# Tap weights in 32x32 tiles over two PSUM banks, with one bank shared by y, the offset convolution and h

## The chip, the cores and the metric

The kernel runs on one Trainium2 chip, on all 8 of its NeuronCores at once. The cores don't talk to each other: core c computes one half of the output channels of one of the four images. The metric is the device time in microseconds of the slowest core.

## The reference

The input x is [4, 128, 128, 128] (image, channel, row, column). The first layer changes only the last 32x32 patch of each image, by up to four rounds of a small attention, stopped by a statistical test. The second layer is where most of the time goes:

```
xd   = relu(group_norm(conv1x1(x, w1)))          # 32 channels
off  = conv3x3(xd, w_off)                         # 18 channels: (dy, dx) for each of 9 taps
out1 = deform_conv(xd, off, w_def)                # each tap reads xd at a bilinear position
out  = relu(group_norm(conv1x1(out1 + xd, w3))) + x
```

For each output pixel and each of the nine taps k, the deformable convolution reads xd at (row + ky + dy, column + kx + dx) with bilinear weights, and multiplies the 32 sampled channels by the 32x32 matrix of that tap.

## The kernel before

Phase 1 (lines before 735) streams x, runs the attention on the patch, computes xd before its normalisation, and ends with the statistics. Phase 2 is the deformable convolution with everything around it. Phase 4 scales, adds the residual and stores; it is written into the end of phase 2 for the usual case.

**Tiling of phase 2.** The image is cut into 8 chunks of 16 rows. In a chunk the 128 columns are cut into four windows q = 0 to 3 of 28 columns, and a rest of 16 columns. Window q lives on partitions 32q to 32q+31. A tile of 512 columns holds 448 regular pixels (16 rows x 28) and 64 of the rest (4 rows x 16). Along these 512 columns the work is in four blocks: three of 6, 5 and 5 rows (168, 140 and 140 columns), and the rest (64). `BLOCKS` lists them, `PAIRS` groups them by two, and `TURN` says by how many quarters of the partitions a block's output is turned against its input.

**One tap** s = 9t + k (chunk t, tap k) goes through these stages. TensorE's `offsets(s)` spreads the offsets to the windows: one matmul to bank `ps_d` (x distances), one to bank `ps_y` (y distances), each of 512 columns of bf16 with 128x128 weights. ScalarE's `distance(s)` copies `ps_d` to `away`; its `fall(s)` copies `ps_y` twice, to `ydown` and `ady`, and then signals `y_ready`. VectorE's `triangle` makes `hat` of `away`, GpSimd's `positive` makes `hatp`, and VectorE's three `weigh` make three of the `planes`. ps_d and ps_y are single banks, so the matmul of tap s to ps_d waits for `away_ready` of tap s-1, and that to ps_y for `y_ready` of tap s-1.

**One set** u = 3t + ky is the three taps of one kernel row. `sample(n)`, for step n = 2u + pair, multiplies transposed strips of xd by the planes and fills two banks of `ps_v`, in 32x32 tiles; the interleaved matmuls of the pair's two blocks go to eight different tiles of the array. In `sample` a block of 6 rows passes 6 x 28 x 3 x 3 = 1512 columns through each of its four tiles, one of 5 rows 1260. ScalarE's `keep(n)` copies the two banks to `vs`. Then `add_taps(n)` multiplies `vs` by the tap matrices, and sums into bank `ps_sum`. Its weights `wbd` are 128x128 with the 32x32 tap matrix four times on a (turned) block diagonal; per step it has two blocks x three kx = 6 matmuls, which are 12 records in the trace, since every fp32 matmul shows as two passes.

**Once per chunk.** `fill(("conv", 0), t)` on TensorE computes the offsets of chunk t, of the tile `shifted` (three copies of xd rows, shifted by one column each), into bank `ps_side`: 4 column tiles at a time, 3 rows ky. ScalarE's `drain` copies it to `x36`. GpSimd's `cut(t, 0..3)` splits x36 into three bf16 parts. The DMA queue of SyncE then places these parts (`place_cuts(t)`, 8 DMAs) for `offsets` of chunk t. `add_up(t)` on VectorE adds xd to ps_sum; `fill(("h", 0/1), t)` multiplies by w3 into ps_side, and ScalarE's `drain` copies this in 6 activations to `h_all`.

**The order of the work.** Each engine has its order written out by hand:

- TensorE runs steps n = 0 to 47. In step n it issues `offsets` of the first tap of `taps_at(n)` (for even n these are two taps, 3n/2+4 and 3n/2+5; for odd n the one tap 3(n-1)/2+6), then `add_taps(n-2)`, then the fills of `uses(n)`, then the second tap's `offsets`, then `sample(n)`. Before step 0 it has issued the taps 0 to 3.
- `uses(n)` puts the convolution of chunk t at step `CONV_STEP(t)` = 6(t-1)-2, but not below 0, and the two h fills of chunk t at steps 6t+8 and 6t+9.
- ScalarE in step n: `distance` and `fall` of the first tap, `keep(n-1)`, the drains, then the second tap.
- GpSimd goes through the taps; after `positive` of tap `SEEN(t)` = 9(t-1)+2 (3 for t = 1) it does cut stages 0 and 1 of chunk t, and after the next tap the stages 2 and 3.
- SyncE's queue, in a loop over t: `place_cuts(t+1)`, which waits for the last cut of chunk t+1; then `load_shifted(t+2)`, 3 DMAs that fill `shifted` for the convolution of chunk t+2; then `load_strips(t+2)`, 8 DMAs; then two loads of x. The convolution of chunk t+2 waits for the 3 DMAs:

```
sp.wait_ge(cut_step, CUTS * (t + 1))            # place_cuts(t),    line 844
...
sp.wait_ge(side_filled, number("conv", 0, t - 1))   # load_shifted(t)
...
for t in range(LAST):
    place_cuts(t + 1)
    if t + 2 <= LAST:
        load_shifted(t + 2)
        load_strips(t + 2)
```

Of the kernel before, what the change touches and what calls it, by code (L numbers as in the profile page):

```python
# [70 lines left out]
TURN = (0, 1, 0, 1)  # L71
# [3 lines left out]
CONV_STEP = lambda t: max(0, 2 * K * (t - 1) - 2)  # L75
H_STEP = 2 * K + 2
# [56 lines left out]
def phase1(nc, a, patch, xdp, xst, gn, h_all, first, last):  # L133
# [6 lines left out]
    with ExitStack() as ctx:  # L140
# [64 lines left out]
        wbd, sel2, w36, pxd, pyd, shifted, xw = first  # L205
# [60 lines left out]
        with nc.Block() as block:  # L266
# [29 lines left out]
            def _(pool):  # L296
# [24 lines left out]
                for dst, src in ((fixed, a["fixed"]), (sel32, a["sel"]), (w36[:, :, :], a["w36"]), (wbd[:, :, :, :], a["wbd"])):  # L321
                    pool.dma_start(dst, src).then_inc(first_loaded, 16)
# [410 lines left out]
def phase2(nc, patch, xdp, xst, gn, h_all, hstat, flag, xres, xres_ready, xown, out, out_stored, first, last):  # L733
# [6 lines left out]
    with ExitStack() as ctx:  # L740
        sb = lambda n, s, d=F32: ctx.enter_context(nc.sbuf_tensor(n, s, d))
        sem = lambda n: ctx.enter_context(nc.semaphore(n))
        wbd, sel2, w36, pxd, pyd, shifted, xw = first
# [11 lines left out]
        vs = sb("vs", [C, K * BANK])  # L755
# [41 lines left out]
        LAST_USES = [use for n in range(STEPS, STEPS + 2 * K) for use in uses(n) if use[0][0] == "h" and use[1] <= LAST]  # L797
# [20 lines left out]
        with nc.Block() as block:  # L818
# [113 lines left out]
            def _(act):  # L932
                def drain(use):
# [7 lines left out]
                    else:  # L941
                        for m in range(2):
                            q, half = 2 * n + m, slice(OWN * m, OWN * m + OWN)
                            source = ps_side[half, 0:MAIN].rearrange("p (r x) -> p r x", x=STRIDE)
                            for ph in range(2):
# [69 lines left out]
            def _(pe):  # L1015
                def fill(use):
                    (kind, n), t = use
                    at_least(pe, side_drained, NUMBER[use] - 1)
# [580 lines left out]
```

## Time and profile before

| | us |
|---|---|
| median of three runs | 493.84 (492.71 to 495.32) |
| the profiled execution | 493.92 |
| its span on the slowest core, core 1 | 492.3 |
| the other cores | 481.0 to 490.6 |
| TensorE busy | 393.9 (80%) |
| VectorE busy | 321.1 (65%) |
| ScalarE busy | 229.6 (47%) |
| GpSimd busy | 120.8 (25%) |

Phase 1 takes the first 170 us of the span, phase 2's steps run from about 192 to 457 us, and the last 35 us are statistics, scaling and stores. A busy share is the union of an engine's instructions over the span. TensorE matmuls of several tiles overlap, so the mean time of one record is far longer than its share of the busy time.

### The profile page before, as it was taken

What the parts mean: (1) busy time and instruction counts of PE and PEld (TensorE: products, weight loads), DVE (VectorE), ACT (ScalarE), POOL (GpSimd) and SP (SyncE); (2) the same over time, 40 slices, a digit from 0 to 9 for tenths busy, and PEclk for the clock granted to TensorE, in tenths of its full rate; (3) what the DMA queues carried; (4) which work ended last, traced back from release to release, by engine and by line L of the source; (5) the groups of instructions that cost most, each with busy time, mean ns of one, the idle gap of its engine ahead of it and who ended that gap; (6) DMA issues with size and microseconds to landing.
All of it is one profiled execution on the core that took longest, in us unless ns stands there. A gap on an engine that the chain in (4) does not pass through costs nothing.

```text
span 492.3 us, 18600 instructions; the slowest of 8 cores (481.0 to 492.3 us)
## 1 busy us (share of the span) xinstructions
PE 393.9 (80%) x8232; PEld 252.5 (51%) x8232; DVE 321.1 (65%) x588; ACT 229.6 (47%) x506; POOL 120.8 (25%) x128
## 2 busy tenths in 40 slices
PE   0856979888573717999999999999999999999400
PEld 0322535443222101667768778677687786878200
DVE  0225647565266528979869879788798797971281
ACT  1301303113111305646756756866668668673281
POOL 5000000401020002626226244262263342420000
PEclk9997868878675555899999999999999999999655
DMA  8998989999800175073620711706307112000056
GB/s 234 314 327 257 301 266 284 259 313 281 235 2 1 42 179 88 14 132 91 124 56 15 140 33 44 141 3 114 71 14 142 31 46 45 5 3 5 0 137 206
DMA packets 60916, 61.47 MB, mean 125 GB/s; under 512 B 34032, under 2 KB 49456, under 8 KB 60320
## 3 DMA queue, kind: packets, MB, share of 16 engines
q1 hardware_dynamic: 59792, 56.97, 44.9%
q0 software_dynamic: 464, 2.79, 2.0%
q8 instruction: 66, 1.08, 0.9%
q10 hardware_dynamic: 576, 0.48, 0.3%
q14 instruction: 18, 0.15, 0.1%
HBM read 51.33 MB, written 6.46 MB: 117 GB/s over the span
## 4 chain that ended last, share of the span: by engine, by line
PE 48%; ACT 5%; DVE 4%; issue 3%; SPq 2%; POOL 1%; DMA 1%; POOLq 0%; DVEq 0%; ACTq 0%
PE ps_v L1081 19%; PE ps_sum L1055 14%; PE ps_side L1027 4%; PE ps_d L1043 3%; PE ps_side L1036 3%; PE ps_y L1045 3%; DVE h_all L1217 2%; SPq L849 2%; ACT h_all L947 2%; ACT away L956 1%; ACT ady L962 1%; ACT ydown L961 1%; PE ps_side L1032 1%; DMA pxd<-cuts 0%; DMA pyd<-cuts 0%
## 5 line engine op out<-in xcount | busy, mean ns | idle before, releaser
L1081 PE MATMUL ps_v<-planes,xT 32*32 32x252 f32 (+5 forms) x5376 | 124.2, 304 | 0.0
L901 POOL TENSOR_SCALAR hatp<-hat 128x512 f32<-128x512 f32 x72 | 67.8, 942 | 194.2 <-DVE hat L1117 187.7
L1081 PEld LDWEIGHTS ps_v<-planes,xT 32*32 32x32 f32 x5376 | 97.5, 105 | 33.7 <-issue 13.7
L1055 PEld LDWEIGHTS ps_sum<-vs,wbd 128*128 128x128 f32 x576 | 78.4, 192 | 7.2 <-issue 1.2
L1055 PE MATMUL ps_sum<-vs,wbd 128*128 128x140 f32 (+2 forms) x576 | 78.4, 286 | 1.0 <-issue 1.0
L956 ACT ACTIVATE away<-ps_d 128x512 f32<-128x512 f32 x72 | 43.4, 603 | 67.4 <-PE ps_d L1043 67.2
L1117 DVE TENSOR_SCALAR hat<-away 128x512 f32<-128x512 f32 x72 | 41.4, 575 | 46.5 <-ACT away L956 46.4
L1133 DVE SCALAR_TENSOR_TENSOR planes<-ydown,hat 128x512 f32<-128x512 f32 x72 | 65.7, 912 | 0.7 <-ACT ady L962 0.6
L1127 DVE SCALAR_TENSOR_TENSOR planes<-ady,hat 128x512 f32<-128x512 f32 x72 | 55.3, 768 | 0.0
L1125 DVE SCALAR_TENSOR_TENSOR planes<-ydown,hatp 128x512 f32<-128x512 f32 x72 | 49.5, 688 | 0.5 <-POOL hatp L901 0.5
L407 PE MATMUL ps_y<-xr,w_in 128*32 128x480 f32 x256 | 45.4, 744 | 4.1 <-issue 2.7
L968 ACT ACTIVATE vs<-ps_v 128x504 f32<-128x504 f32 (+1 forms) x96 | 42.7, 512 | 7.1 <-PE ps_v L1081 7.1
L961 ACT ACTIVATE ydown<-ps_y 128x512 f32<-128x512 f32 x72 | 42.9, 596 | 4.1 <-DVE planes L1125 3.5
L962 ACT ACTIVATE ady<-ps_y 128x512 f32<-128x512 f32 x72 | 43.4, 603 | 0.0
L1043 PE MATMUL ps_d<-pxd,sel 128*128 128x512 bf16 x72 | 29.1, 404 | 11.8 <-DMA pxd<-cuts 10.8
L531 DVE BATCH_NORM_STATS2 y2stat<-ps_y 128x6 f32<-128x480 f32 x32 | 21.1, 660 | 25.5 <-PE ps_y L407 25.2
L1045 PE MATMUL ps_y<-pyd,sel 128*128 128x512 bf16 x72 | 28.8, 400 | 3.8 <-ACT ady L962 2.9
L426 PE MATMUL ps_k<-patch,proj 128*32 128x512 f32 x32 | 18.7, 717 | 14.0 <-DMA others<-in_patches 14.0
L342 ACT ACTIVATE xres<-ps_y 128x256 f32<-128x256 f32 x16 | 6.2, 385 | 49.4 <-PE ps_y L416 49.4
L947 ACT ACTIVATE h_all<-ps_side 64x224 f32<-64x224 f32 x64 | 22.5, 352 | 14.0 <-PE ps_side L1036 13.4
L1027 PE MATMUL ps_side<-shifted,w 96*32 96x448 f32 x192 | 26.2, 641 | 3.1 <-ACT shifted L976 3.1
L319 POOL COPY shifted<-xres 32x2286 f32<-32x2286 f32 (+1 forms) x3 | 6.3, 2086 | 85.2 <-ACT xres L342 85.1
(216 smaller groups left out, 450.9 us busy)
## 6 DMA issues: line engine op xcount, KB each, us to landing
xr<-in_x SPq DMA_DIRECT2D x16, 1920.0 KB, 13.6
shifted<-xd_padded SPq DMA_DIRECT2D x21, 320.0 KB, 5.1
xres<-in_xown SPq DMA_DIRECT2D x16, 256.0 KB, 4.1
out<-h_all SPq DMA_DIRECT2D x14, 256.0 KB, 4.1
xw<-xd_padded SPq DMA_DIRECT2D x28, 80.0 KB, 3.4
xd_padded<-xres SPq DMA_DIRECT2D x4, 520.0 KB, 7.3
others<-in_patches SPq DMA_DIRECT2D x1, 1536.0 KB, 12.2
h_all<-in_sel POOLq DMA_DIRECT2D x1, 1152.0 KB, 7.6
```

What stands on the lines that cost most here:

```text
L407: mm = nc.tensor.matmul(ps_y2[IMG[b], h, 0:UNIT], wf, xr[:, j, b, h * UNIT:(h + 1) * UNIT], start=True, stop=True)
L901: in_turn(nc.gpsimd.tensor_scalar(hatp[:, s % 2, :], hat[:, s % 2, :], -1.0, 1.0, ALU.mult, ALU.mult), hatp_ready, s + 1)
L956: nc.scalar.activation(away[:, s % 2, :], ps_d[:, :], ACT.Abs).then_inc(away_ready, 1)
L961: nc.scalar.activation(ydown[:, s % 2, :], ps_y[:, :], ACT.Copy)
L962: nc.scalar.activation(ady[:, s % 2, :], ps_y[:, :], ACT.Abs).then_inc(y_ready, 1)
L1027: mm = nc.tensor.matmul(bank[WINDOW * q:WINDOW * q + WINDOW, 0:MAIN], w36[:, ky, :], shifted[:, HALO - 1 + ky:HALO - 1 + ky + ROWS, STRIDE ...
L1043: nc.tensor.matmul(ps_d[:, :], sel2[:, 0, k, :], pxd[:, t % 2, :], start=True, stop=True).then_inc(d_filled, 1)
L1055: mm = nc.tensor.matmul(ps_sum[:, SUM_AT[g]:SUM_AT[g + 1]], wbd[:, TURN[g], K * ky + kx, :], vs[:, V_AT[g] + kx * WIDTHS[g]:V_AT[g] + (kx ...
L1081: mm = nc.tensor.matmul(out[IC * quad:IC * quad + IC], xT[part, t % 2, at + r * WINDOW:at + (r + 1) * WINDOW], moving, start=(r == i0 + ky ...
L1125: nc.vector.scalar_tensor_tensor(target, ydown[:, s % 2, :], 0.0, hatp[:, s % 2, :], ALU.max, ALU.mult).then_inc(planes_ready, 1)
L1127: nc.vector.scalar_tensor_tensor(target, ady[:, s % 2, :], -1.0, hat[:, s % 2, :], ALU.add, ALU.mult)
L1133: nc.vector.scalar_tensor_tensor(target, ydown[:, s % 2, :], 0.0, hat[:, s % 2, :], ALU.min, ALU.mult)
```

## The change

The tap matrices are no longer laid out as a 128x128 block diagonal (`wbd`, 1152 KB) but as the bare 32x32 matrices, once for each group of 32 partitions (`wtap`, 144 KB). `add_taps` runs once per set u, in odd steps from 3 on, with u = (n-3)/2, and again after the last step. It issues 3 kx x 4 row groups x 2 classes = 24 matmuls in 32x32 tiles. A class is a run of columns with one turn: columns 0 to 231 (the rest block and the 6-row block) with turn 0 go to the first bank of `ps_sum`, columns 232 to 511 (the two 5-row blocks) with turn 1 to the second. For this the blocks' columns in `vs` are reordered and `TURN` is (0, 1, 1, 0).

`ps_sum` has two banks now. All eight PSUM banks were in use, so `ps_side` becomes the same bank as `ps_y`: a fill waits for `y_ready` of the last tap placed there, and the y matmul of the next tap waits for `side_drained` of the last fill.

The fills are all in odd steps. `CONV_STEP(t)` is 6(t-1)-5, but not below 0: step 0 for chunk 1 as before, and for the chunks 2 to 7 the steps 1, 7, 13, 19, 25, 31, which were 4, 10, 16, 22, 28, 34. The h fills are at 6t+9 and 6t+11. `keep(n)` waits for `taps_added` of set n//2 - 1 (count n//2). The addition of xd is in three pieces instead of two, and `count` moves from tap 0 to tap 5 of a chunk. GpSimd's `SEEN` and `CUT_AT`, and the order of SyncE's queue, are as before.

```diff
-TURN = (0, 1, 0, 1)
+TURN = (0, 1, 1, 0)
+COLUMNS_AT = (64, 232, 372, 0)
+REGULAR_AT = GROUP * EDGE
+CLASSES = ((0, 232, 0), (232, BANK, 1))
...
-CONV_STEP = lambda t: max(0, 2 * K * (t - 1) - 2)
-H_STEP = 2 * K + 2
+CONV_STEP = lambda t: max(0, 2 * K * (t - 1) - 5)
+H_STEP = 2 * K + 3
 SEEN = lambda t: max(K, TAPS * (t - 1) + 2)
 CUT_AT = ((0, (0, 1)), (1, (2, 3)))
 TURN_AT = 7
 ADD_AT = TAPS + 5
+COUNT_AT = 5
...
-        ps_sum = ctx.enter_context(nc.psum_tensor("ps_sum", [C, BANK], F32))
+        ps_sum = ctx.enter_context(nc.psum_tensor("ps_sum", [C, len(CLASSES), BANK], F32))
...
-        ps_side = ctx.enter_context(nc.psum_tensor("ps_side", [C, BANK], F32))
+        ps_side = ps_y
...
-                if (n - H_STEP - b) % (2 * K) == 0 and n >= H_STEP + b:
-                    found += [(("h", b), (n - H_STEP - b) // (2 * K))]
+                if (n - H_STEP - 2 * b) % (2 * K) == 0 and n >= H_STEP + 2 * b:
+                    found += [(("h", b), (n - H_STEP - 2 * b) // (2 * K))]
...
                 def keep(n):
                     act.wait_ge(v_filled, n + 1)
-                    at_least(act, taps_added, n - 1)
+                    at_least(act, taps_added, n // 2)
                     for g in PAIRS[n % 2]:
-                        done = nc.scalar.activation(vs[:, V_AT[g]:V_AT[g + 1]], ps_v[:, g, 0:K * WIDTHS[g]], ACT.Copy)
+                        done = nc.scalar.activation(vs[:, :, COLUMNS_AT[g]:COLUMNS_AT[g] + WIDTHS[g]],
+                                                    ps_v[:, g, 0:K * WIDTHS[g]].rearrange("p (k w) -> p k w", k=K), ACT.Copy)
...
+                placed = {"y": 0, "side": 0}
+
                 def fill(use):
                     (kind, n), t = use
                     at_least(pe, side_drained, NUMBER[use] - 1)
+                    at_least(pe, y_ready, placed["y"])
+                    placed["side"] = NUMBER[use]
...
                     at_least(pe, y_ready, s)
+                    at_least(pe, side_drained, placed["side"])
+                    placed["y"] = s + 1
                     nc.tensor.matmul(ps_y[:, :], sel2[:, 1, k, :], pyd[:, t % 2, :], start=True, stop=True).then_inc(y_filled, 1)
 
-                def add_taps(n):
-                    u, pair = divmod(n, 2)
+                def add_taps(u):
                     t, ky = divmod(u, K)
-                    pe.wait_ge(v_kept, n + 1)
-                    if ky == 0 and pair == 0:
+                    pe.wait_ge(v_kept, 2 * u + 2)
+                    if ky == 0:
                         at_least(pe, sums_ready, t)
-                    for g in PAIRS[pair]:
-                        for kx in range(K):
-                            mm = nc.tensor.matmul(ps_sum[:, SUM_AT[g]:SUM_AT[g + 1]], wbd[:, TURN[g], K * ky + kx, :],
-                                                  vs[:, V_AT[g] + kx * WIDTHS[g]:V_AT[g] + (kx + 1) * WIDTHS[g]],
-                                                  start=(ky == 0 and kx == 0 and g == 0), stop=False, skip_group_check=True)
+                    for kx in range(K):
+                        for r in range(4):
+                            for c, (lo, hi, turn) in enumerate(CLASSES):
+                                part, quad = slice(IC * r, IC * r + IC), (r - turn) % 4
+                                mm = nc.tensor.matmul(ps_sum[IC * quad:IC * quad + IC, c, lo:hi], wtap[part, K * ky + kx, :], vs[part, kx, lo:hi],
+                                                      start=(ky == 0 and kx == 0), stop=False, skip_group_check=True)
                     mm.then_inc(taps_added, 1)
...
                 for n in range(STEPS):
                     for s in taps_at(n)[:1]:
                         offsets(s)
-                    if n >= 2:
-                        add_taps(n - 2)
+                    if n % 2 and n >= 3:
+                        add_taps((n - 3) // 2)
                     for use in uses(n):
                         fill(use)
                     for s in taps_at(n)[1:]:
                         offsets(s)
                     sample(n)
-                add_taps(STEPS - 2)
-                add_taps(STEPS - 1)
+                add_taps(SETS - 1)
```

## Rows read from the trace of the kernel before

**Rows 1.** Busy time by stretch: length, busy us (x records) of each engine, PEclk, DMA share, GB/s.

```profile
285.80:318.80 33.00, 32.85 (x819) 24.58 (x819) 27.84 (x43) 22.62 (x53) 13.36 (x14) 1.00 0.36 70
```

**Rows 2.** The chain of waits in order of time, one chunk: start us, us, what.

```profile
281.43 2.27 PE ps_v L1081 x74
...
284.24 1.57 PE ps_sum L1055 x12
285.81 0.89 PE ps_side L1027 x8
...
287.67 0.75 PE ps_side L1027 x8
288.42 0.11 PE ps_side L1032 x8
...
289.07 2.69 PE ps_v L1081 x112
...
292.31 1.33 PE ps_sum L1055 x12
...
307.38 0.87 PE ps_side L1036 x2
...
318.84 0.89 PE ps_side L1027 x8
```

**Rows 3.** Timeline of TensorE and ScalarE in two steps: start us, us, instruction.

```profile
301.07 0.39 PE L1043 MATMUL ps_d<-pxd,sel 128*128 128x512 bf16 x1
...
302.46 0.60 ACT L962 ACTIVATE ady<-ps_y 128x512 f32<-128x512 f32 x1
...
307.08 0.76 ACT L968 ACTIVATE vs<-ps_v 128x420 f32<-128x420 f32 x2
...
308.27 0.71 ACT L947 ACTIVATE h_all<-ps_side 64x224 f32<-64x224 f32 x2 [0.43 <-PE ps_side L1036]
...
309.95 0.22 ACT L949 ACTIVATE h_all<-ps_side 64x64 f32<-64x64 f32 x1
```

**Rows 4.** Timeline of VectorE and GpSimd from tap SEEN to the last cut of a chunk.

```profile
289.72 0.43 DVE L1117 TENSOR_SCALAR hat<-away 128x512 f32<-128x512 f32 x1 [1.61 <-ACT away L956]
...
290.29 0.93 POOL L901 TENSOR_SCALAR hatp<-hat 128x512 f32<-128x512 f32 x1 [4.10 <-DVE hat L1117]
...
296.43 1.48 POOL L916 TENSOR_TENSOR cuts<-left,cuts 128x512 bf16<-128x512 f32 x1
```

**Rows 5.** Timeline of SyncE's DMA queue in the same chunk, and the landing of `shifted`.

```profile
297.93 3.37 SPq L849 DMA_DIRECT2D pxd<-cuts  x4
...
305.00 1.70 SPq L827 DMA_DIRECT2D shifted<-xd_padded  x3
...
DMA to landing us min/median/max: 4.1/5.1/6.4
```

**Rows 6.** Timeline of the start of phase 2, steps 0 to 4.

```profile
192.22 1.72 PE L1027 MATMUL ps_side<-shifted,w 96*32 96x448 f32 x8
...
193.59 0.59 ACT L962 ACTIVATE ady<-ps_y 128x512 f32<-128x512 f32 x1
...
202.12 1.48 POOL L916 TENSOR_TENSOR cuts<-left,cuts 128x512 bf16<-128x512 f32 x1
...
203.62 2.47 SPq L849 DMA_DIRECT2D pxd<-cuts  x3
...
210.25 1.69 SPq L827 DMA_DIRECT2D shifted<-xd_padded  x3
```

**Rows 7.** Busy time by stretch around an idle time of TensorE in phase 1.

```profile
128.00:132.50 4.50, 0.42 (x1) 0.00 (x0) 1.68 (x6) 0.84 (x2) 0.00 (x0) 0.74 0.96 298
132.50:136.80 4.30, 4.09 (x19) 1.62 (x23) 0.80 (x2) 0.52 (x2) 1.64 (x1) 0.50 0.45 83
```

**Rows 8.** The chain of waits at the end of the steps.

```profile
453.61 3.11 PE ps_sum L1055 x24
```

**Rows 9.** Waits of TensorE in phase 1: who waited for what, us in total, times, longest.

```profile
PE ps_y L416 <- issue: 4.3, 1, 4.3
```

More of the change, by code:

```diff
@@ L204, in phase1 @@
         wts = sb("wts", [B * IC, B * PATCH])
-        wbd, sel2, w36, pxd, pyd, shifted, xw = first
+        wtap, sel2, w36, pxd, pyd, shifted, xw = first
         sizes = np.cumsum([0, 2 * TAPS * C, BANK, PADROWS * PW, PPIX, PPIX, PPIX]).tolist()
@@ L320, in _ @@
                 pool.wait_ge(y1_copied, TABLES_AFTER)
-                for dst, src in ((fixed, a["fixed"]), (sel32, a["sel"]), (w36[:, :, :], a["w36"]), (wbd[:, :, :, :], a["wbd"])):
+                for dst, src in ((fixed, a["fixed"]), (sel32, a["sel"]), (w36[:, :, :], a["w36"]), (wtap[:, :, :], a["wtap"])):
                     pool.dma_start(dst, src).then_inc(first_loaded, 16)
@@ L742, in phase2 @@
         sem = lambda n: ctx.enter_context(nc.semaphore(n))
-        wbd, sel2, w36, pxd, pyd, shifted, xw = first
+        wtap, sel2, w36, pxd, pyd, shifted, xw = first
         w3, same, g3, b3, last_loaded = last
@@ L754, in phase2 @@
         xT = sb("xT2", [C, 2, XW])
-        vs = sb("vs", [C, K * BANK])
+        vs = sb("vs", [C, K, BANK])
         sums = sb("sums", [C, BANK])
@@ L791, in uses @@
             for b in range(2):
-                if (n - H_STEP - b) % (2 * K) == 0 and n >= H_STEP + b:
-                    found += [(("h", b), (n - H_STEP - b) // (2 * K))]
+                if (n - H_STEP - 2 * b) % (2 * K) == 0 and n >= H_STEP + 2 * b:
+                    found += [(("h", b), (n - H_STEP - 2 * b) // (2 * K))]
             return found
         FIRST_USES = [(("conv", 0), 0)]
-        LAST_USES = [use for n in range(STEPS, STEPS + 2 * K) for use in uses(n) if use[0][0] == "h" and use[1] <= LAST]
+        LAST_USES = [use for n in range(STEPS, STEPS + 2 * K + 6) for use in uses(n) if use[0][0] == "h" and use[1] <= LAST]
         USES = FIRST_USES + [use for n in range(STEPS) for use in uses(n)] + LAST_USES
@@ L943, in drain @@
                             q, half = 2 * n + m, slice(OWN * m, OWN * m + OWN)
-                            source = ps_side[half, 0:MAIN].rearrange("p (r x) -> p r x", x=STRIDE)
+                            source = ps_side[half, REGULAR_AT:].rearrange("p (r x) -> p r x", x=STRIDE)
                             for ph in range(2):
@@ L949, in drain @@
                             done = nc.scalar.activation(rows[:, GROUP * m:GROUP * m + GROUP, W - EDGE:],
-                                                        ps_side[half, MAIN:].rearrange("p (r x) -> p r x", x=EDGE), ACT.Copy)
+                                                        ps_side[half, 0:REGULAR_AT].rearrange("p (r x) -> p r x", x=EDGE), ACT.Copy)
                     done.then_inc(side_drained, 1)
@@ L1143, in add_up @@
                 def add_up(t):
-                    dve.wait_ge(taps_added, 2 * K * (t + 1))
+                    dve.wait_ge(taps_added, K * (t + 1))
                     if t:
@@ L1148, in add_up @@
                     rows = xw[:, t % XW_SETS, :].rearrange("p (r j) -> p r j", j=WINDOW)
-                    nc.vector.tensor_tensor(sums[:, 0:MAIN].rearrange("p (r x) -> p r x", x=STRIDE), ps_sum[:, 0:MAIN].rearrange("p (r x) -> p r x", x=STRIDE),
-                                            rows[:, HALO:HALO + ROWS, HALO:HALO + STRIDE], ALU.add)
-                    nc.vector.tensor_tensor(sums[:, MAIN:].rearrange("p (r x) -> p r x", x=EDGE), ps_sum[:, MAIN:].rearrange("p (r x) -> p r x", x=EDGE),
-                                            rows[:, ZROWS + HALO:ZROWS + HALO + GROUP, W - EDGE - EDGE_FROM:WINDOW - HALO], ALU.add).then_inc(sums_ready, 1)
+                    nc.vector.tensor_tensor(sums[:, 0:REGULAR_AT].rearrange("p (r x) -> p r x", x=EDGE), ps_sum[:, 0, 0:REGULAR_AT].rearrange("p (r x) -> p r x", x=EDGE),
+                                            rows[:, ZROWS + HALO:ZROWS + HALO + GROUP, W - EDGE - EDGE_FROM:WINDOW - HALO], ALU.add)
+                    for c, (lo, hi, turn) in enumerate(CLASSES):
+                        lo = max(lo, REGULAR_AT)
+                        first, after = (lo - REGULAR_AT) // STRIDE, (hi - REGULAR_AT) // STRIDE
+                        done = nc.vector.tensor_tensor(sums[:, lo:hi].rearrange("p (r x) -> p r x", x=STRIDE), ps_sum[:, c, lo:hi].rearrange("p (r x) -> p r x", x=STRIDE),
+                                                       rows[:, HALO + first:HALO + after, HALO:HALO + STRIDE], ALU.add)
+                    done.then_inc(sums_ready, 1)
                 def count(t, b):
@@ L1191, in _ @@
                         add_up(t - 1)
-                    if k == 0 and t >= 2:
+                    if k == COUNT_AT and t >= 2:
                         count(t - 2, 0)
@@ L1504, in program @@
             keep = lambda n, s, d=F32: early.enter_context(nc.sbuf_tensor(n, s, d))
-            first = (keep("wbd", [C, 2, TAPS, C]), keep("sel2", [C, 2, TAPS, C], BF16), keep("w36", [K * IC, K, WINDOW]), keep("pxd", [C, 2, BANK], BF16),
+            first = (keep("wtap", [C, TAPS, IC]), keep("sel2", [C, 2, TAPS, C], BF16), keep("w36", [K * IC, K, WINDOW]), keep("pxd", [C, 2, BANK], BF16),
                      keep("pyd", [C, 2, BANK], BF16), keep("shifted", [K * IC, ZROWS, W]), keep("xw", [C, XW_SETS, XW]))
@@ L1554, in layout @@
     w36[..., 0:2 * TAPS] = woff.transpose(4, 2, 3, 1, 0).reshape(K, IC, K, 2 * TAPS)
-    wbd = np.zeros((4, IC, 2, TAPS, 4, IC), np.float32)
-    for q in range(4):
-        for n in range(2):
-            wbd[(q + n) % 4, :, n, :, q] = i["L1_conv_w_def"].reshape(IC, IC, TAPS).transpose(1, 2, 0)
+    wtap = np.tile(i["L1_conv_w_def"].reshape(IC, IC, TAPS).transpose(1, 2, 0), (4, 1, 1))
     quarters = np.arange(PIX).reshape(QUARTERS, QROWS // STEP_ROWS, STEP_ROWS, W)
```

4 lines of the change are left out of this document (1 added, 3 removed).

## Prediction

> **What bounds the kernel now.** I read the busy times by stretch first. In one chunk of phase 2, 33.0 us long, TensorE is busy 32.85 us, VectorE 27.84, ScalarE 22.62 and GpSimd 13.36, at a granted clock of 1.00, which is 2.4 GHz [rows 1]. The reader is to see that TensorE hardly ever stops, and that VectorE has 5.2 us to spare. Next comes the chain of waits in order of time: from one convolution fill (285.81) to the next (318.84) it stays on TensorE almost throughout, so 33.03 us is a sum of TensorE's own pieces [rows 2]. From it I take the terms below. Then the timelines, for what ScalarE, VectorE, GpSimd and SyncE's queue need between two pieces of TensorE [rows 3 to 6]: the change moves TensorE's work past these, and there lies the risk.
>
> **TensorE's pieces** [rows 2]. A sample takes 2.69 us in even steps and 2.27 in odd ones. The offsets of one tap cost 0.54 (281.43 + 2.27 = 283.70, and the taps start at 284.24). The tap sums cost 1.57 and 1.33 by turns, 2.90 per set. The convolution fill takes 289.07 - 285.81 - 0.54 = 2.72, an h fill 0.87 to 0.91 (I use 0.91).
>
> **The new tap sums.** In the convolution, each kernel row passes 448 + 64 columns through four tiles side by side, and the third takes 0.75 + 0.11 = 0.86 us, so 1.68 ns per column for both passes of fp32. By this the longest tile of an even sample (1512 columns) needs 2.54 us and that of an odd one (1260) 2.12; they took 2.69 and 2.27. So eight tiles run side by side at the pace of the longest, and 0.15 is added. The new `add_taps` is built as `sample` is: 3 kx x 280 columns x 1.68 ns = 1.41, and 0.15, is 1.56 us per set. The bounds: 1.41 if nothing is added, 2.90 if nothing is won. I take 1.56, since sample is the nearest row. It saves 1.34 us x 24 sets = 32 us of TensorE's work.
>
> The Trainium skill says in TensorEngine Tiling (Array Packing), Gotcha 1, that different row tiles cannot access the same PSUM bank at a time. Here the four row groups of a class share a bank, so by that rule they would take turns: 3 x 4 x 280 columns x 1.68 ns = 5.6 us per set in place of 1.56. But the four row groups of a block in `sample` share a bank too, and 1512 columns in each passed in 2.69 us, where turns would need 4 x 2.54.
>
> **What the two offsets of an even step now cost.** Before, a step's `add_taps` lay between `offsets` of its first and second tap and covered ScalarE. Now even steps have neither taps nor fills there. Counted from the first tap's ps_d matmul, ScalarE has emptied ps_y (away, ydown, ady) 2.0 us later (301.07 to 303.06) [rows 3]. Only then may the second tap's y matmul start, and with 0.35 for it the sample begins at 2.35. So an even step takes 2.35 + 2.69 = 5.05. An odd step takes 0.54 + 1.56 + 2.27 = 4.37, with an h fill 5.28, with the convolution 7.09. The new wait of the fill for `y_ready` is due at 2.0 and the fill is reached at 2.1: free. The wait of the next y matmul for the drain: behind an h fill ScalarE does `keep` of two blocks (the shorter pair takes 0.76 [rows 3], so this one about 1.0) beside the fill and then the six activations, 1.9 us (308.27 to 310.17); TensorE's sample of 2.27 and the ps_d matmul just cover it. Price 0, at most 0.3 per fill. A chunk is then 3 x 5.05 + 2 x 5.28 + 7.09 = 32.8 us against 33.03. The saved 4.0 us per chunk go back into ScalarE's latency.
>
> **What the earlier convolution runs into.** It waits for `load_shifted`, and that stands in SyncE's queue behind `place_cuts` of the chunk before, which waits for GpSimd's last cut. The cut is tied to taps (SEEN), not to CONV_STEP, and hasn't moved. In the trace the last cut ends at 297.91 and the queue starts at once: 297.93, eight DMAs, and the loads of `shifted` at 305.00, the third 1.2 us on; 5.1 us to landing makes 311.3 [rows 4, 5]. The convolution that needs them ran at 318.84 [rows 2], 7.5 us later. Three steps earlier would have been 303.0, behind the taps of the odd step: 8 us too soon.
>
> Now the same in the new order, with 0 at the start of a convolution fill (step 6t-5, chunk t+1):
> - 2.72 fill, 2.27 sample: 5.0. Even step: 10.05. Odd step with h: 15.3. Step 6t-2 begins; its second tap is SEEN(t+1).
> - ScalarE: ps_y of the first tap empty at 17.3, `keep` of the odd pair 0.76, away 0.6: 18.7. VectorE's hat starts at 18.8, and hatp 0.57 later: 19.4 [rows 3, 4].
> - From hatp to the end of the last cut 297.91 - 290.29 = 7.6: 27.0. The eight DMAs 305.00 - 297.93 = 7.1: 34.1. Third load 1.2, landing 5.1 (4.1 to 6.4): 40.4.
> - TensorE reaches the fill at 15.3 + 5.05 + 5.28 + 5.05 + 2.1 = 32.8.
>
> So it waits 7.6 us at each convolution, and behind the waiting fill stand sample, all later offsets, and so VectorE, which has 28 us of work in 40. The period is 40.4 us instead of 33.03.
>
> **The clock.** After 4.3 us without matmuls at 128 to 132.5 TensorE ran at a granted 0.50 (1.2 GHz) through 132.5 to 136.8 [rows 7]. An idle time of 7.6 us per chunk would do the same: 4.1 us of busy time there at half speed is 2 us lost. Bounds 0 and 4.9 (fill and sample wholly at half speed). I take 2.0 per stall, six stalls, so 42.4 per period.
>
> **The start.** Convolution 1 (step 0) now waits for `y_ready` of tap 4: ady ends at 194.2 where the fill began at 192.2, so cuts(1) end 2.0 later than 203.6 [rows 6]: 205.6. Queue 210.25 - 203.62 = 6.6, then 1.2 and 5.1: convolution 2 starts at 218.5, in step 1. Before it ran at about the same time (218.6), but in step 4. That is three steps lost.
>
> **The sum.** Convolution 7 starts at 218.5 + 5 x 42.4 = 430.5. Behind it: its own 2.72 + 2.27 and the clock's 2.0; then steps 32 to 47: seven even ones with offsets (35.35), four odd with h and offsets (21.1), two odd without fill (8.7), two odd with h and no offsets (2 x 4.74), one bare even (2.7): 84.4. The last sample ends at 514.9; it ended at 453.61 [rows 8]: +61.3. The final tap sums wait for `keep` and then take 1.56, 2.4 in place of 3.11: -0.7. In phase 1 the weights' load shrinks by 1.03 MB, while TensorE waits 4.3 us for x [rows 9] with the DMA at 298 GB/s [rows 7]: between 0 and -3.5, I take -2.5, as the load is in flight together with x's last ones. The xd addition in three pieces and the moved `count` lie in VectorE's idle time, 0 (0.2 per chunk uncovered). Total +58.1 on 493.92, which is 552.0; the profiled execution is 0.1 from the median.
>
> **Rivals.**
> 1. The load is in time after all (were the place in SyncE's queue not what holds the convolution). Then 32.8 per chunk, less 0.7 and 2.5: some 489 to 490.5, 0.7% faster than before. For it: today 7.5 us of slack. Against: the move is three steps, 15 us. Chance 0.06.
> 2. Neither stall counts, since ScalarE gets ahead: -32 - 0.7 - 2.5 gives 459, VectorE's 27.84 per chunk being the floor. ScalarE cannot read ps_y before it is written, so 0.03.
> 3. The row groups take turns at the bank: each set +4.0. The chain from fill to cut holds one set (5 x 4), the steps after convolution 7 eight sets (32): about 604. Chance 0.03.
> 4. As forecast, without the clock's loss: 540. This and the forecast are one case with 0.88, of which two thirds go to a loss of clock.
>
> **How the numbers follow.** Slower: 0.88 + 0.03, less a little for what I haven't seen: 0.90. Faster by over 0.5% (what a measurement here can tell from no change): 0.08; within 0.5%: 0.02. The range: no clock loss and landing at its earliest (5 us over five periods) with 8 us for a shorter chain through VectorE and GpSimd gives 527, so 525; the clock's 4.9 in place of 2.0 at each stall (+17) and 0.3 at each fill (+5) gives 574.
>
> **What would show it.** Right: in TensorE's waits a wait of 6 to 9 us before ps_side<-shifted, six times with the first longer; two convolution fills 40 to 43 us apart; SyncE's queue with `shifted` issued after the place of cuts, landing just before the fill; 1.4 to 1.7 us per set for the tap sums; 1.1 to 1.6 us waiting for ady in each even step; VectorE busy below 70% of a chunk; a clock below 1.00 after each stall. Wrong: the fill starting at once, or periods near 33 us.

## The result: 15% slower, and where the profile shows it

The changed kernel takes 565.65 us (563.43 to 568.85, ten runs) against 493.51 before (490.74 to 495.96, ten runs beside them): 1.147 times the time, with a 95% interval of 1.144 to 1.150. The forecast was 552.0 with a range of 525 to 574. The profiled execution took 563.71 us, with a span of 561.9 on core 0 and 549.8 to 560.7 on the others.

The busy times and the slices of the profile's page, after the change:

```profile
PE 380.5 (68%) x8808; PEld 208.6 (37%) x8808; DVE 315.4 (56%) x596; ACT 230.0 (41%) x506; POOL 119.0 (21%) x128
...
PE   0849797966361626866885884984994898989600
...
PEclk9978886786665567996995996997799899999855
```

TensorE's share fell from 80% to 68%, though its clock was lower for part of the time. Each slice is 14 us. In the PE row slice 15 has a 2, and from there on every third has a hole (22, 25, 28 and 31 have 5, 4, 4 and 4), with PEclk at 5, 6 and 7 in the first three of them: a hole once per chunk. The waits of TensorE in phase 2 name it (us in total, times, longest):

```profile
PE ps_y L1034 <- DMA shifted<-xd_padded: 55.2, 6, 15.0
PE ps_d L1050 <- ACT away L958: 12.4, 22, 0.6
PE ps_y L1054 <- ACT ady L964: 11.3, 22, 0.5
```

The first line is the convolution fill of the chunks 2 to 7. Each waits for the DMAs that fill `shifted`: once 15.0 us, then five times about 8. The chain of waits from one such fill to the next (start us, us, what), to be laid beside [rows 2]:

```profile
286.66 0.60 ACT away L958
287.29 0.23 DVE hat L1125
287.54 0.85 SPq L851
...
293.45 0.76 SPq L851
...
294.26 0.47 SPq L829
...
294.77 0.50 SPq L829
...
295.31 6.40 DMA shifted<-xd_padded
...
301.85 1.72 PE ps_y L1034 x8
...
307.19 4.00 PE ps_v L1090 x76
...
316.80 1.57 PE ps_sum L1065 x40
```

In [rows 2] the chain never left TensorE. Here it leaves TensorE and comes to SyncE's queue, through eight `place_cuts` DMAs (L851, 287.54 to 294.26), the three loads of `shifted` (L829), 6.40 us of landing, and only then to the fill. What let the queue start at 287.54 has to be read with the program: the chain names ScalarE's `away` and VectorE's `hat`, but `hat` ran until 287.80 and nothing in the queue waits for it. `place_cuts` waits for GpSimd's last cut, and that ended at 287.51, as the timeline shows:

```profile
286.04 1.47 POOL L918 TENSOR_TENSOR cuts<-left,cuts 128x512 bf16<-128x512 f32 x1
```

The fill itself takes 5.34 us (301.85 to 307.19), twice the 2.72 of before, and the sample behind it 4.00 in place of 2.27: the clock. Last the new tap sums: 1.57 us for a set.

One even step, in the timeline of TensorE:

```profile
453.98 0.39 PE L1050 MATMUL ps_d<-pxd,sel 128*128 128x512 bf16 x1
454.20 0.38 PE L1054 MATMUL ps_y<-pyd,sel 128*128 128x512 bf16 x1
455.14 0.38 PE L1050 MATMUL ps_d<-pxd,sel 128*128 128x512 bf16 x1 [0.56 <-ACT away L958]
456.03 0.39 PE L1054 MATMUL ps_y<-pyd,sel 128*128 128x512 bf16 x1 [0.51 <-ACT ady L964]
456.35 2.76 PE L1090 MATMUL ps_v<-planes,xT 32*32 32x84 f32 x120
459.05 0.39 PE L1050 MATMUL ps_d<-pxd,sel 128*128 128x512 bf16 x1
```

Between the two taps there is nothing now that TensorE could do while ScalarE empties the banks: it stands 0.56 and 0.51 us, in 22 steps, 23.7 us in all. The change's own gain (24 sets x 1.33 us = 32 us, from 2.90 us a set to 1.57) is given back by this for the most part.

### The profile page after: what moved, and what is told of

Same layout as the page of the kernel before. It is cut to its first block, busy times and chain, and to the rows that moved or that the text cites. A ratio compares the mean times of both kernels' runs of the same rounds, so it can differ in the third digit from the quotient of the medians.

```text
span 561.9 us, 19831 instructions; the slowest of 8 cores (549.8 to 561.9 us)
## 1 busy us (share of the span) xinstructions
PE 380.5 (68%) x8808; PEld 208.6 (37%) x8808; DVE 315.4 (56%) x596; ACT 230.0 (41%) x506; POOL 119.0 (21%) x128
## 3 DMA queue, kind: packets, MB, share of 16 engines
q8 instruction: 71, 1.16, 0.8%
## 4 chain that ended last, share of the span: by engine, by line
PE 38%; SPq 10%; DMA 7%; ACT 5%; issue 5%; DVE 4%; POOL 1%; ACTq 0%; POOLq 0%; DVEq 0%
PE ps_v L1090 19%; SPq L851 8%; DMA shifted<-xd_padded 7%; PE ps_sum L1065 5%; PE ps_y L1034 5%; PE ps_y L1043 3%; PE ps_d L1050 2%; DVE h_all L1229 2%; PE ps_y L1054 2%; ACT ydown L963 2%; ACT ady L964 2%; SPq L829 1%; SPq L857 1%; ACT away L958 1%; PE ps_y L1039 1%
## 5 line engine op out<-in xcount | busy, mean ns | idle before, releaser
L1090 PE MATMUL ps_v<-planes,xT 32*32 32x252 f32 (+5 forms) x5376 | 131.1, 308 | 1.5 <-issue 1.4
L1090 PEld LDWEIGHTS ps_v<-planes,xT 32*32 32x32 f32 x5376 | 101.4, 106 | 38.7 <-issue 12.1
L1125 DVE TENSOR_SCALAR hat<-away 128x512 f32<-128x512 f32 x72 | 36.0, 500 | 121.0 <-ACT away L958 121.0
L1034 PE MATMUL ps_y<-shifted,w 96*32 96x448 f32 x192 | 38.7, 901 | 60.3 <-DMA shifted<-xd_padded 55.2
L1141 DVE SCALAR_TENSOR_TENSOR planes<-ydown,hat 128x512 f32<-128x512 f32 x72 | 68.0, 944 | 1.0 <-ACT ady L964 0.6
L970 ACT ACTIVATE vs<-ps_v 128x504 f32<-128x504 f32 (+1 forms) x96 | 42.4, 502 | 15.0 <-PE ps_sum L1065 14.0
L411 PE MATMUL ps_y<-xr,w_in 128*32 128x480 f32 x256 | 43.0, 706 | 4.4 <-issue 3.0
L1065 PE MATMUL ps_sum<-vs,wtap 32*32 32x280 f32 (+1 forms) x1152 | 40.1, 378 | 0.9 <-ACT vs L970 0.9
L942 ACT ACTIVATE x<-ps_y 128x512 f32<-128x512 f32 x8 | 4.8, 597 | 86.5 <-PE ps_y L1039 86.5
L1034 PEld LDWEIGHTS ps_y<-shifted,w 96*32 96x32 f32 x192 | 7.0, 160 | 64.9 <-issue 64.9
L1065 PEld LDWEIGHTS ps_sum<-vs,wtap 32*32 32x32 f32 x1152 | 25.9, 104 | 11.6 <-issue 8.9
```

The source lines that it names most:

```text
L411: mm = nc.tensor.matmul(ps_y2[IMG[b], h, 0:UNIT], wf, xr[:, j, b, h * UNIT:(h + 1) * UNIT], start=True, stop=True)
L1034: mm = nc.tensor.matmul(bank[WINDOW * q:WINDOW * q + WINDOW, 0:MAIN], w36[:, ky, :], shifted[:, HALO - 1 + ky:HALO - 1 + ky + ROWS, STRIDE ...
L1065: mm = nc.tensor.matmul(ps_sum[IC * quad:IC * quad + IC, c, lo:hi], wtap[part, K * ky + kx, :], vs[part, kx, lo:hi], start=(ky == 0 and kx ...
L1090: mm = nc.tensor.matmul(out[IC * quad:IC * quad + IC], xT[part, t % 2, at + r * WINDOW:at + (r + 1) * WINDOW], moving, start=(r == i0 + ky ...
L1141: nc.vector.scalar_tensor_tensor(target, ydown[:, s % 2, :], 0.0, hat[:, s % 2, :], ALU.min, ALU.mult)
```

## The experiments

The theory: the 72 us come from one constant. `CONV_STEP` three steps earlier puts the fill ahead of the loads that it needs, since these stand behind `place_cuts` in SyncE's queue; the rest of the loss is the clock that falls in these waits. The rivals: the shared bank, the tiles, or a load that would be late in any place. The changed kernel with only the constant put back was not run. Each ratio below is to the kernel before on the same chip, 487.5 to 488.6 us there; the times of two experiments are compared by these ratios, so that a difference of 4.3% below means 4.3% of the time of the kernel before. Each interval is some 0.5% wide to either side, so differences of 1% or less between two experiments are not clear of noise.

**The constant alone, in the kernel before.** The block diagonal, the banks and all else stay.

```diff
-CONV_STEP = lambda t: max(0, 2 * K * (t - 1) - 2)
+CONV_STEP = lambda t: max(0, 2 * K * (t - 1) - 5)
```

> The kernel before with only CONV_STEP changed, from 2K(t-1)-2 to 2K(t-1)-5: no tiles, no shared bank. Theory L: this constant by itself makes the loss. By the rows of before the second tap of step 6t-2 is issued 18.6 us after the fill, hatp 1.8 later, the cuts end 7.6 after that, the queue 7.1 and 1.2, landing 5.1 to 6: 41.4 to 42.3 us between fills and some 3 for the clock, so six waits of 7 to 15 us and 555 to 570 us in all. Rival S: 492 to 496 us, since nothing of the bank is shared.

Measured: 568.37 us, ratio 1.162 (1.156 to 1.169). Its main wait of TensorE:

```profile
PE ps_side L1027 <- DMA shifted<-xd_padded: 69.3, 6, 16.4
```

As expected, one constant makes the whole loss, and a little more. Neither tiles nor banks are needed for it.

**The load ahead of `place_cuts`, in the changed kernel.**

```diff
 for t in range(LAST):
+    if t + 2 <= LAST:
+        load_shifted(t + 2)
     place_cuts(t + 1)
     if t + 2 <= LAST:
-        load_shifted(t + 2)
         load_strips(t + 2)
```

> The changed kernel with one move in SyncE's queue: load_shifted(t+2) stands ahead of place_cuts(t+1) and so waits only for the convolution fill before it. Theory L (the convolution waits for a load that is queued behind the placing of the cuts): the wait of TensorE for shifted<-xd_padded (55 us in six waits) goes to under 3 us, the granted clock stays 1.00 through the steps, a chunk takes 32.8 us (3 x 5.05 + 2 x 5.28 + 7.09), and the time is 488 to 496 us, no more than 1% from the kernel before the change. Rival S (the shared bank and the bare even steps cost the 72 us): the time stays above 540 us.

Measured: 513.05 us, ratio 1.054 (1.046 to 1.061). The waits for `shifted` are gone but for one of 3.1 us at the start, so that the queue's order is what makes the convolution wait is shown. It gives back 9.3 of the 14.7%. But 513 is far from the 488 to 496 that were expected. Its waits of TensorE between 187 and 470 us:

```profile
PE ps_d L1051 <- ACT away L959: 12.4, 22, 0.6
PE ps_y L1055 <- ACT ady L965: 11.1, 22, 0.5
PE ps_sum L1066 <- issue: 9.9, 6, 2.4
PE ps_v L1091 <- issue: 6.8, 7, 4.2
...
PE ps_y L1035 <- DMA shifted<-xd_padded: 3.1, 1, 3.1
```

New are 16.7 us of "issue", in which TensorE waited for nothing that the profile shows. (Left out is a line of 6.0 us in 38 pieces of 0.16 us, one of which stands in the timeline below: the ps_d matmul ahead of each has no record in this trace.) In the timeline:

```profile
318.47 2.76 PE L1091 MATMUL ps_v<-planes,xT 32*32 32x84 f32 x120
321.39 0.38 PE L1055 MATMUL ps_y<-pyd,sel 128*128 128x512 bf16 x1 [0.16 <-issue]
321.70 0.67 PE L1066 MATMUL ps_sum<-vs,wtap 32*32 32x232 f32 x9
324.75 1.61 PE L1066 MATMUL ps_sum<-vs,wtap 32*32 32x232 f32 x39 [2.37 <-issue]
```

The stop lies inside one `add_taps`, after 9 of 48 records, where no instruction waits for a semaphore. The DMA view of that moment (321.8 to 324.8 us) holds one transfer of the instruction queue:

```profile
q8 instruction: 1, 0.02, 2.4%
```

None fell between 313 and 321.8, and the one before it was at 312.53. These are blocks of 16 KB of the instruction stream (1.16 MB in 71 packets). In the six stops of over 1 us in the steps of this kernel the last block had started 2.4 to 2.8 us before TensorE went on, and the gap to the block before it was 7.5 to 9.4 us. In the kernels below, too, TensorE goes on 2.6 to 3.1 us after the start of a block in every stop of over 2 us. That it waits for the block is read from this closeness; no run holds a block back on purpose. A gap alone does not make a stop, though: the kernel before has one of 7.9 us (236.04 to 243.96) and hardly stops.

The stops cost more than their own length, since the clock falls behind some of them. The longest, and what follows:

```profile
216.50 0.35 PE L1091 MATMUL ps_v<-planes,xT 32*32 32x84 f32 x8 [4.18 <-issue]
...
219.38 5.10 PE L1091 MATMUL ps_v<-planes,xT 32*32 32x84 f32 x120
```

```profile
217.40:224.10 6.70, 5.84 (x114) 3.32 (x118) 5.64 (x8) 3.49 (x8) 3.57 (x4) 0.50 0.02 5
```

This sample took 5.10 us, where the one at 318.47 took 2.76 at a clock of 1.00. The granted clock was expected to stay at 1.00 through the steps. It read 0.50 in three stretches, 20.5 us in all: 193.5 to 200.3, behind the wait of 3.1 us for `shifted`, 217.4 to 224.2, and 285.6 to 292.4, behind a stop of 2.08 us.

**The same swap in the kernel before.**

> The kernel before with the same move in SyncE's queue. Theory L: the load had 7.5 us to spare, so nothing changes: within 0.5% of 493.5 us. If the queue's order costs something in itself (the cuts are placed 1.7 us later), up to 1% slower; a gain of over 0.5% would mean that the load was late somewhere before as well.

Measured: 491.85 us, ratio 1.003 (0.998 to 1.007): no difference. So the swap itself costs nothing that can be told, and the 5% belong to the changed kernel.

**Warm matmuls before the fill, in the changed kernel.** They fill the wait and compute nothing that is used.

```diff
+if t >= 2:
+    for _ in range(32):
+        nc.tensor.matmul(bank[:, :], sel2[:, 0, 0, :], sel2[:, 0, 0:4, :]..., start=True, stop=True)
 if t:
     pe.wait_ge(shifted_loaded, 16 * K * t)
```

> The changed kernel with 32 idle matmuls (512 columns of bf16, 0.21 us each at 2.4 GHz, 6.8 us) ahead of the wait for the load, in convolutions 2 to 7. They write the bank that the fill then starts anew. If the clock's fall comes of the idle time, the granted clock stays at 1.00 over the fills, each fill takes 2.7 us in place of 5.3, and the time falls by six times 2.6 to 4.4 us, to 540 to 550 us. If the clock falls for another reason: 564 to 568 us. If the matmuls outlast the wait, above 568.

Measured: 551.89 us, ratio 1.127 (1.121 to 1.134), so 2% or 9.6 us less than the changed kernel, below what was expected. The timeline of one stall:

```profile
287.98 7.07 PE L1031 MATMUL ps_y<-sel 128*128 128x512 bf16 x32
296.68 0.96 PE L1038 MATMUL ps_y<-shifted,w 96*32 96x448 f32 x8 [1.64 <-DMA shifted<-xd_padded]
```

And the stretches around it (length, busy of PE, PEld, DVE, ACT and POOL, granted clock, DMA share, GB/s):

```profile
296.00:298.00 2.00, 1.32 (x24) 0.58 (x28) 0.00 (x0) 0.00 (x0) 0.00 (x0) 1.00 0.75 108
298.00:300.00 2.00, 2.00 (x24) 0.74 (x20) 0.00 (x0) 0.00 (x0) 0.00 (x0) 0.50 0.75 187
```

The fill began at full clock and fell to 0.50 inside. Over the six stalls the fills took 5.27, 4.42, 4.04, 2.73, 4.41 and 4.41 us: 9.0 us above six times 2.72, where the changed kernel had 13.4 in its fills and 3.5 in two samples. Only the fill at 340.58, 0.27 us behind the warm matmuls, kept 2.73. So the clock's part is real: this kernel is some 9.6 us faster, and its fills lose 4.4 us less (13.4 less 9.0), the samples behind them up to 3.5 less. It does not take the clock's loss away wholly. Why the clock fell at or inside four fills that had only 1.6 to 2.4 us of idle time ahead of them stays open; more idle matmuls, up to the very moment of landing, were not tried.

**The second tap's offsets inside the sample.** From here on every kernel has the load first. The stretch after 9 of a sample's 15 groups covers ScalarE.

```diff
-def sample(n):
+def sample(n, between=None):
...
+        if i == SPLIT_AT and between is not None:    # SPLIT_AT = 9
+            offsets(between)
...
-for s in taps_at(n)[1:]:
-    offsets(s)
-sample(n)
+second = taps_at(n)[1:]
+sample(n, second[0] if second else None)
```

> e1_load_first, and in even steps the offsets of the second tap are issued in the middle of the sample (after 9 of its 15 groups of matmuls) instead of ahead of it, so that 1.6 us of sample cover the emptying of ps_y. Theory P (the bare even steps cost 1.45 us each on TensorE's path): the waits of TensorE for away and ady (24 us per run together) fall to under 12, even steps take 4.2 to 4.4 us in place of 5.05, and the time falls by 14 to 20 us against e1_load_first, to 493 to 500 us. Rival V (VectorE or instruction fetches set the pace there): less than 6 us, 507 us or more.

Measured: 492.78 us, ratio 1.011 (1.007 to 1.014): 4.3% or 21 us less than with the load first alone, a little more than expected. Its even step:

```profile
329.45 0.39 PE L1052 MATMUL ps_d<-pxd,sel 128*128 128x512 bf16 x1
329.68 0.38 PE L1056 MATMUL ps_y<-pyd,sel 128*128 128x512 bf16 x1
329.99 1.91 PE L1094 MATMUL ps_v<-planes,xT 32*32 32x84 f32 x72
331.83 0.39 PE L1052 MATMUL ps_d<-pxd,sel 128*128 128x512 bf16 x1
332.05 0.38 PE L1056 MATMUL ps_y<-pyd,sel 128*128 128x512 bf16 x1
332.36 1.08 PE L1094 MATMUL ps_v<-planes,xT 32*32 32x252 f32 x48
333.38 0.39 PE L1052 MATMUL ps_d<-pxd,sel 128*128 128x512 bf16 x1
```

It takes 3.93 us (329.45 to 333.38) in place of 5.07, and the 23.5 us of waiting for `away` and `ady` are down to 0.3: that ScalarE's latency was what the even step had to pay is shown. Stops without a releaser remain, as the waits say:

```profile
PE ps_v L1094 <- issue: 11.0, 8, 3.3
```

**The block diagonal back, with two classes and one call per set.** 6 matmuls a set, 12 records, in place of 24.

```diff
-for r in range(4):
-    for c, (lo, hi, turn) in enumerate(CLASSES):
-        ... nc.tensor.matmul(ps_sum[IC * quad:IC * quad + IC, c, lo:hi], wtap[part, K * ky + kx, :], vs[part, kx, lo:hi], ...)
+for c, (lo, hi, turn) in enumerate(CLASSES):
+    ... nc.tensor.matmul(ps_sum[:, c, lo:hi], wbd[:, turn, K * ky + kx, :], vs[:, kx, lo:hi], ...)
```

> e1_load_first with the tap weights as block diagonal again: per set 6 matmuls (12 records) with 128x128 weights on 232 and 280 columns in place of 24 (48 records); order, banks and waits are as in e1_load_first. If the tiles' gain is on the path: a set costs 2.6 to 2.9 us in place of 1.57, 24 x 1.0 to 1.3 more: 25 to 31 us slower than e1_load_first, less what the instruction stream, 72 instructions a set shorter, gives back (up to 10 us): 528 to 542 us. If the tiles' gain is eaten by the larger instruction stream: 508 to 518 us.

Measured: 516.97 us, ratio 1.059 (1.054 to 1.065). A set:

```profile
345.67 2.75 PE L1064 MATMUL ps_sum<-vs,wbd 128*128 128x232 f32 x12
```

It takes 2.68 us (to 348.35) against 1.57, which is 1.11 x 24 = 27 us more work for TensorE, yet only 0.55% or 3 us more time, a difference that the intervals do not tell from none. In the kernel with the load first the 32x32 tiles therefore gain almost nothing. Here the stops of over 0.25 us without a releaser come to 5.3 us in place of 16.7, and the clock fell once behind them (at 247.0, for 3.4 us) in place of twice for 6.8 us each. By an estimate from these numbers that is 11 us and 5 us of the 24 that the tiles fail to bring; the rest is not accounted for.

**Is it the traffic of the loads?** Two kernels. In the first, the second and third load of `shifted` wait for one tap each, so that they no longer come in one burst:

```diff
 for n in range(K):
+    if t >= 3 and n:
+        sp.wait_ge(y_filled, TAPS * (t - 2) + n - 1)
     sp.dma_start(shifted[IC * n:IC * n + IC, :, :], ...)
```

> e1_load_first with the three loads of shifted spread: the second and third of each chunk wait for the y matmuls of the next even step and the next odd step. In e1_load_first TensorE stops for 2 to 3 us once per chunk inside a sequence of matmuls that waits for no semaphore, while the loads of shifted are in flight; its instruction blocks of 16 KB come every 4 to 5 us, but there 9.4 us apart (312.53, 321.91). Theory F (the block waits behind the loads' packets): with the loads apart no two blocks are more than 7 us apart, the stop goes below 1 us, and the time falls by 8 to 15 us, to 498 to 505 us. Rival N (the stops have another cause): 511 us or more.

Measured: 511.2 us, ratio 1.046 (1.041 to 1.051), not clear of the 1.054 of the load first alone, and the two "issue" lines still hold 10.0 and 5.1 us. In the second, each load brings one row instead of all 20, which leaves the other 19 rows of the convolution's input unloaded:

> e1_load_first with one row in place of 20 in each load of shifted, so the offsets of chunks 1 to 7 are those of old rows (left out of the computation: the other 19 rows). Theory F: without the loads' packets the instruction blocks come regularly, and TensorE's stops of 2 to 3 us are gone: 492 to 500 us, near to the 490 that its own pieces give. Rival N: 511 us or more.

Measured: 503.75 us, ratio 1.030 (1.025 to 1.036), with 6.3 and 3.3 us at the same two places: between what was expected for either theory. So the traffic of `shifted` has a part in the stops and in the time, some 11 us by the ratios, but a good part stays without it, and it helps little to spread it.

**Is it the number of instructions?** The same work in 64x64 tiles, each with the tap matrix twice on its diagonal: 12 matmuls per set instead of 24. Counted as the trace has them, two passes and a weight load to each, that is 48 instructions per set instead of 96, for the same columns.

```diff
-TURN = (0, 1, 1, 0)
+TURN = (0, 2, 2, 0)
+WIDE = 2 * IC
...
-for r in range(4):
+for r in range(2):
     for c, (lo, hi, turn) in enumerate(CLASSES):
-        part, quad = slice(IC * r, IC * r + IC), (r - turn) % 4
+        part, half = slice(WIDE * r, WIDE * r + WIDE), (r - turn) % 2
```

> e1_load_first with the tap weights in 64x64 tiles as in e9_wide_split, and no split of the sample. The tile work per set should stay at 1.57 us, with 48 instructions fewer per set. Theory I: the stops inside and behind the tap sums (17.5 us in e1_load_first, nearly none before) fall to under 7 us, and the time from 513 to 500 to 505 us (1.025 to 1.035 of before). Rival: the stops sit at the same program places with the same length: 510 us or more.

Measured: 494.17 us, ratio 1.016 (1.011 to 1.021): 3.7% or 18 us less than with 32x32 tiles, a larger gain than expected. A set, in the timeline:

```profile
323.66 1.65 PE L1067 MATMUL ps_sum<-vs,wtap 64*64 64x232 f32 x24
325.23 1.13 PE L1045 MATMUL ps_y<-sums,w3r 128*128 128x512 f32 x2
```

The stops, in TensorE's waits between 187 and 470 us:

```profile
PE ps_v L1092 <- issue: 4.5, 3, 2.2
```

And one whole chunk by busy time:

```profile
302.46:335.74 33.28, 30.05 (x816) 18.55 (x815) 27.38 (x44) 22.80 (x52) 13.31 (x14) 1.00 0.36 70
```

The set takes the same 1.57 us (323.66 to 325.23), the work is the same, and what differs is the shape of the tiles and with it the length of the stream; the stops fall from 16.7 to 4.5 us and the chunk to 33.28. The stretches at a clock of 0.50 shrink too: 195.0 to 201.8 and 218.9 to 222.3, 10.2 us in all, against 20.5 in the three with 32x32 tiles. The stops account for 12 of the 18 us, and half of the 10.3 us, 5 us, is an estimate of the clock's part. That the 32x32 tiles cost these 18 us is shown. That it is by the number of their instructions is supported by two kernels, since the block diagonal, with 24 instructions per set, also had few stops; a kernel with the same tiles and another number of instructions was not run. How it comes about is argued only: a sample passes 240 instructions in 2.7 us, the densest piece of the stream, and the old tap sums, 48 per set in 2.9 us, were the pause in which the next block could come; 96 in 1.57 us are hardly one.

**Both repairs together, and a third.** The split sample with 64x64 tiles:

> e5_split_sample with the tap weights in 64x64 tiles (two 32x32 matrices on the diagonal, the classes turned by 0 and 2 quarters): per set 12 matmuls (24 records) in place of 24 (48), the same columns side by side. Theory I (TensorE's stops of 1 to 3 us come of a longer instruction stream at a higher rate): the stops of e5_split_sample (10.6 us in sequences without a wait) fall to under 5 us and the time by 5 to 9 us, to 0.99 to 1.00 of the kernel before. Rival W: 64x64 tiles cost more per set or the stops stay: 1.008 to 1.02 of before.

Measured: 482.56 us, ratio 0.989 (0.985 to 0.992), 1.1% ahead of the kernel before and 14% ahead of the changed one. A chunk in it, by busy time:

```profile
299.10:331.00 31.90, 31.16 (x818) 18.02 (x822) 28.27 (x44) 23.22 (x53) 13.42 (x13) 1.00 0.39 72
```

TensorE is busy 31.16 of 31.90 us and VectorE 28.27. Two of its waits between 187 and 470 us:

```profile
PE ps_v L1095 <- issue: 6.4, 4, 3.0
PE ps_y L1037 <- issue: 3.1, 4, 2.0
```

Of the second line 2.0 us are no stop: that fill, at 187.03, waited for `ady`, which ended at 186.93. Stops of 6.4 and 1.1 us remain, more than the 5 us that were expected. With the loads spread as well:

> e9_wide_split with the three loads of shifted spread over three steps, as in e7_loads_apart. If the loads still hold up instruction blocks: 2 to 4 us faster than e9_wide_split. Otherwise equal within 0.4%.

Measured: 483.39 us, ratio 0.992 (0.989 to 0.994): the same as without the spreading, within the intervals.

## Why the prediction was right, and where its sizes were off

The forecast's mechanism, its place and its count are what the trace shows: six stalls, the first longer, `shifted` landing just ahead of each fill, VectorE busy 27.45 of 44.20 us (62%), the clock down after each stall. The experiments bear it out from both sides: the constant alone makes the loss, and the load's place alone takes the waits away and with them about two thirds of it. Against the profiled execution the sum came out 11.7 us low. By its own steps:

- **The tap sums**, forecast 1.56 us a set from `sample`'s pace in [rows 2]: 1.57. The rival in which row groups take turns at a bank (5.6 us a set, 604 us) is out. The Trainium skill's rule behind it, in TensorEngine Tiling (Array Packing), Gotcha 1, that different row tiles cannot access one PSUM bank at a time, is not what this trace shows: three kx times 280 columns pass in 1.57 us with four row tiles on one bank, each in a column group of its own.
- **The even step**, 5.05: 5.07. The odd step with h, 5.28: 5.43. I had priced the h fill at the 0.91 of [rows 2]; it takes 1.05 to 1.06 now (461.16 to 462.21). The wait for ady was seen as 1.1 to 1.6 us per even step; it is 1.07, for away and ady together, just below.
- **The chain from fill to fill**, forecast 40.4 without the clock. From 257.67 to SyncE's first DMA at 287.54 there are 29.87 us, of which 2.56 are the slower fill: 27.3 against 27.0. These 27.3 us include GpSimd's cuts: from hatp at 279.91 to the end of the last cut at 287.51 it took the 7.6 us of [rows 4]. The eight DMAs took 6.72 against 7.1 [rows 5], the step to the third load 1.05 against 1.2, landing 6.40 against 5.1. The landing was mis-sized: it took 5.8 to 6.5 us in the six stalls, near the top of the 4.1 to 6.4 of [rows 5], of which I had taken the middle. The five waits after the first are 7.7 to 8.4 us against 7.6.
- **The clock**, forecast 2.0 us per stall. This is the other mis-sized term. I had halved the speed for a busy time of 4.1 us, as in [rows 7]. Here the fills took 4.41, 5.28, 5.27, 4.76, 5.27 and 4.74 us, and two of the samples behind them 4.00 and 4.06 in place of 2.27: 16.9 us in all, 2.8 per stall. How it fell is in the trace:

```profile
252.00:254.00 2.00, 0.00 (x0) 0.00 (x0) 0.00 (x0) 0.00 (x0) 0.00 (x0) 0.67 0.92 225
254.00:256.00 2.00, 0.00 (x0) 0.00 (x0) 0.00 (x0) 0.00 (x0) 0.00 (x0) 0.50 1.15 220
...
301.80:307.20 5.40, 5.36 (x56) 2.08 (x64) 0.00 (x0) 0.00 (x0) 0.00 (x0) 0.50 0.71 144
```

  TensorE stopped at 249.64, and the clock went to 0.50, which is 1.2 GHz, within 252 to 254, and was there for the rest of the wait; it stayed there through the whole of a 5.4 us fill. The Trainium skill, in TensorE: Matmul & The Clock Gate, "HAM oscillation — how this bites in real kernels", tells of a kernel that waits for a DMA in every tile and so starts each tile's compute at the lower clock; the trace agrees, with six fills out of six.
- **The start**, conv 2 at 216.0 (218.5, less 2.5 of phase 1): 215.06. Two errors cancel here. The wait for `y_ready` cost the 2.0 us that were forecast, but the last tap ahead of the fill came 4.6 us earlier than before (187.12 against 191.68) and not 2.5; the landing took 5.95 us and not 5.1. How much of the 4.6 is the change's is open, as that tap's time lay between 180.4 and 191.7 on the eight cores before, and between 177.4 and 187.1 after.
- **The whole.** Conv 2 0.9 us earlier than forecast; five periods of 44.24 on average against 42.4, +9.2; 87.1 us from conv 7 to the last sample's end against 84.4, +2.7, some of it two stretches of 0.5 us without a releaser; behind it -0.2 against before in place of -0.7, +0.5. Together 11.5, and 552.0 + 11.5 = 563.5 against 563.71.

**What the prediction had wrong** is a rival. For "the load is in time after all" it gave 32.8 us a chunk and 489 to 490.5 us. With the load in time the chunks took 36.0 to 39.2 us and the kernel 513. The step that failed is "So eight tiles run side by side at the pace of the longest, and 0.15 is added", used as if a tile's only price were its time on the array: the sum had no term for the instructions that feed it. The 32.8 itself stands: 64x64 tiles gave 33.28. In the changed kernel the term hardly shows, with 1.4 us of stops in its steps; that this is because TensorE stands 8 us per chunk anyway is argued. The rival also had no clock loss in it, and there was one: the kernel with the load first took 42.05 us from its second to its third convolution, a stretch without h fills for which the forecast's pieces give 31.0. Stops made 5.1 us of the difference (4.18 and 0.88), and the clock at 0.50 made 4.9: the fill took 5.28 in place of 2.72, and a sample 5.10 in place of 2.76. One us is left over. The kernel with 64x64 tiles took 38.7 there in the same way, with a stop of 2.19 and a fill at 0.50.

## What to carry to other kernels

Before an instruction is moved earlier, find the place in the queue of the transfer that it waits for, and price the whole chain up to that place; the slack of 7.5 us that the trace showed was less than the 15 us of the move, so the loss came once per chunk, and a clock loss with it. Where work is taken out from between two dependent steps, price what it covered: here 24 sets x 1.33 us saved, 23.7 us of uncovered ScalarE returned, until the second step was put inside the sample. And of two tilings with the same time on the array, take the one with fewer instructions.

## What the runs showed of the chip that was not expected

- TensorE stops for 1.3 to 4.2 us with no semaphore to wait for, and in stops of over 2 us goes on 2.5 to 3.1 us after a 16 KB block of the instruction queue starts. Halving the instructions of the tap sums (96 to 48 per set) cut these stops from 16.7 to 4.5 us and the time by 18 us. Cutting the loads of `shifted` to a twentieth left 9.6 at the same places.
- 64x64 tiles with two 32x32 blocks on the diagonal and plain 32x32 tiles take the same 1.57 us a set.
- The clock may fall inside a fill that starts at full speed: 1.64 us idle, 1.00 at the start, 0.50 two us later. It also fell behind stops inside the steps, of 4.18 and 2.08 us with the load first and of 2.19 us with 64x64 tiles, but not behind one of 2.37 us (324.75 to 326.3 ran at 1.00).
